# Gathering each tile of 128 edges once in the graph-attention passes, and scaling it out of place

## The diff under test

Each tile is gathered once (392 gathers instead of 416) into one of 44 ring slots, and stays there raw. Since a tile can serve two steps, the slot of a step is no longer a constant: each engine that reads the ring loads sixteen slot numbers of a group into registers. A table row now holds, in this order, the source ends of the heads and for each head its 64 features and a 1, so that scaling by the exponential also makes the denominators. VectorE scales a row out of place into one of seven rows (three in a tile of its own and four behind the ring), and into one of twelve in the last 32 steps of L1 and L2a, where the ring has free slots. ScalarE copies the source ends of the sixteen steps of a group into a small tile (sixteen ACTIVATE of 128x4 or 128x1), for which VectorE's logits wait. In L2a and L2b the tops of the segments go into the scaled row with a copy per step. SyncE watches the landings and tells ScalarE and GpSimd by a count which tiles are there and which slots are free; the loads of the bf16 one-hots of the destinations (`dsthot`) are issued by ScalarE. The fade of a block's sums is one instruction where there were two.

```diff
-        RING = {"L0": 44, "L1": 48, "L2a": 48, "L2b": 48, "L3": 48}
+        RING = {"L0": 44, "L1": 44, "L2a": 44, "L2b": 44, "L3": 48}
...
-        WIDTH = {"L0": D, "L1": D, "L2a": D, "L2b": HID, "L3": D}
-        EXTRAS = {"L1": HEADS, "L2a": 2 * HEADS, "L2b": 2, "L3": 1}
+        WIDTH = {"L0": D, "L1": SENT, "L2a": SENT, "L2b": PART, "L3": D}
+        EXTRAS = {"L1": 0, "L2a": HEADS, "L2b": 1, "L3": 1}
...
+        def wait_sent(eng, stage, k):
+
+            late = k - (STEPS - HELPED)
+            if late < 0 or stage == "L2b":
+                if k >= SENDS:
+                    eng.wait_ge(step_summed.sem, step_summed.at(stage, k - SENDS + 1))
+            elif late >= SENDS_LATE:
+                eng.wait_ge(step_summed.sem, step_summed.at(stage, k - SENDS_LATE + 1))
...
-        GATHERS = {**each_of(SUMMING, STEPS), "L0": PADDED}
+        GATHERS = {**each_of(SUMMING, PADDED), "L3": STEPS}
... (GpSimd, gather)
-                    elif k >= many:
+                    elif k >= many and stage == "L3":
                         pool.wait_ge(step_summed.sem, step_summed.at(stage, k - many + 1))
+                    elif k >= many and k % G == 0:
+                        pool.wait_ge(tiles_freed.sem, tiles_freed.at(stage, (k - many) // G + 1))
... (SyncE)
+            def relay_tiles(stage):
+
+                for q in range(QUADS):
+                    landed(sp, stage, G * q)
+                    sp.sem_inc(tiles_ready.sem, 1)
+                    m = q - BEHIND
+                    if 0 <= m < FREED:
+                        steps = sp.value_load(freeI[0:1, m:m + 1], min_val=1, max_val=STEPS)
+                        sp.wait_ge(row_scaled.sem, steps + row_scaled.at(stage, 0))
+                        sp.sem_inc(tiles_freed.sem, 1)
... (VectorE, logits)
                     elif q == 2:
-                        landed(dve, stage, GS * g)
+                        dve.wait_ge(sources_taken.sem, sources_taken.at(stage, g + 1))
                         previous(1)
-                        ins = vec.tensor_tensor(by_step(L), by_step(A), ring[:, slot:slot + GS, width:width + heads], ALU.add)
+                        ins = vec.tensor_tensor(by_step(L), by_step(A), taken(g, heads), ALU.add)
...
+                def put_tops(k):
+                    g, i = divmod(k, GS)
+                    if i == 0:
+                        dve.wait_ge(tops_put.sem, tops_put.at(stage, g + 1))
+                    wait_sent(dve, stage, k)
+                    vec.tensor_copy(sent_row(stage, k)[:, width:width + heads], tops[:, g % 2, i * heads:(i + 1) * heads])\
+                        .then_inc(tops_sent.sem, 1)
+
                 def scale(k):
-                    j = k % RING[stage]
-                    if k % GS == 0:
-                        dve.wait_ge(alphas_put.sem, alphas_put.at(stage, k // GS + 1))
+                    g, i = divmod(k, GS)
+                    if i == 0:
+                        placed[0] = load_rows(dve, g)
+                        dve.wait_ge(alphas_put.sem, alphas_put.at(stage, g + 1))
+                    if helper(stage, k) != "vector":
+                        return
+                    wait_sent(dve, stage, k)
+                    row, o = ring_row(placed[0][i])[:, heads:heads + width], sent_row(stage, k)[:, 0:width]
                     if heads > 1:
-                        z = ring[:, j, 0:width].rearrange("p (h f) -> p h f", h=heads)
-                        ins = vec.tensor_tensor(z, z, ring[:, j, width:width + heads].unsqueeze(2)
-                                                .to_broadcast([P, heads, width // heads]), ALU.mult)
+                        ins = vec.tensor_tensor(o.rearrange("p (h f) -> p h f", h=heads), row.rearrange("p (h f) -> p h f", h=heads),
+                                                alphas[:, g % 2, i * heads:(i + 1) * heads].unsqueeze(2)
+                                                .to_broadcast([P, heads, PART]), ALU.mult)
... (ScalarE)
+                def take_sources(g):
+
+                    quad = act.value_load(quadI[0:1, g:g + 1], min_val=0, max_val=QUADS - 1)
+                    placed = load_rows(act, g)
+                    if g > 1:
+                        act.wait_ge(logit_ops.sem, logit_ops.at(stage, LOGIT_OPS[stage] * (g - 1)))
+                    act.wait_ge(tiles_ready.sem, quad + tiles_ready.at(stage, 1))
+                    for i in range(GS):
+                        last = sc.activation(taken(g, heads)[:, i, :], ring_row(placed[i])[:, 0:heads], ACT.Copy)
+                    last.then_inc(sources_taken.sem, 1)
...
                 for g in range(NG):
+                    load_places(4 * g + 8)
                     spread_hots(stage, 4 * g)
                     spread_hots(stage, 4 * g + 1)
+                    load_places(4 * g + 9)
                     if g:
                         fade_open(stage, g)
                     put_alphas(stage, g)
+                    load_places(4 * g + 10)
                     spread_hots(stage, 4 * g + 2)
                     spread_hots(stage, 4 * g + 3)
+                    load_places(4 * g + 11)
+                    if g + 1 < NG:
+                        take_sources(g + 1)
```

More of the change, by code:

```diff
@@ L48 @@
 HELPED = 2 * GS
+BEHIND = 9
 SETTLED = TILES - 1 + EARLY
@@ L205, in build @@
         score = sb("score", [P, 2, GS])
+        alphas = sb("alphas", [P, 2, GS * HEADS])
+        tops = sb("tops", [P, 2, GS * HEADS])
         at = [0]
@@ L261, in build @@
         ones = sb("ones", [P, P])
-        w1, w2 = sb("w1", [P, KC, D]), sb("w2", [P, KC, D])
+        w12 = sb("w12", [P, 2 * KC * D])
+        w1, w2 = (w12[:, i * KC * D:(i + 1) * KC * D].rearrange("p (k n) -> p k n", k=KC) for i in range(2))
+        APART = 3
+        SENDS, SENDS_LATE = APART + 4, APART + 9
+        FREE_SLOT = (PADDED - 1) % RING["L1"] + 1
+        assert RING["L1"] + SENDS - APART == 48
+        assert (STEPS - HELPED - (BLOCKS - 1)) % RING["L1"] > (FREE_SLOT + SENDS_LATE - APART - 1) % 48
+        sent = w12[:, 0:APART * (SENT + HEADS)].rearrange("p (s c) -> p s c", s=APART)
         wz1, wz2 = sb("wz1", [P, KC, ZW]), sb("wz2", [P, KC, ZW])
@@ L276, in build @@
         wff1, wff2 = sb("wff1", [P, KC, FF]), sb("wff2", [P, FF // P, D])
-        dsthotF = [w[:].rearrange("p k n -> p (k n)") for w in (w1, w2)]
+        dsthotF = [w12[:, i * KC * D:(i + 1) * KC * D] for i in range(2)]
         dots = wz1
@@ L334, in build @@
         HEADS_OF = {"L1": HEADS, "L2a": HEADS, "L2b": 1, "L3": 1}
-        WIDTH = {"L0": D, "L1": D, "L2a": D, "L2b": HID, "L3": D}
-        EXTRAS = {"L1": HEADS, "L2a": 2 * HEADS, "L2b": 2, "L3": 1}
+        WIDTH = {"L0": D, "L1": SENT, "L2a": SENT, "L2b": PART, "L3": D}
+        EXTRAS = {"L1": 0, "L2a": HEADS, "L2b": 1, "L3": 1}
+        TOPPED = ("L2a", "L2b")
         LOGIT_OPS = {"L1": 5, "L2a": 3, "L2b": 3, "L3": 1}
@@ L368, in rstd_at, with by_part, acc_parts, y_parts @@
             return (gat_rstd if name == "gat" else rstd)[:, i:i + 1]
-        def by_head(table, heads):
-            return table[:, 0:BLOCKS * heads].rearrange("p (b h) -> p b h", h=heads)
+        def by_part(flat):
+            return flat.rearrange("p (h f) -> p h f", f=PART)[:, :, 0:HID]
+        def acc_parts(b):
+            return by_part(at_block(ACC, b)[:, 0:SENT])
+        def y_parts(b):
+            return by_part(at_block(Y, b)[:, BODY:BODY + SENT])
+        def ends_of(heads, which):
+            at = HEADS - heads if heads == HEADS else BODY - 2
+            return slice(at + which * heads, at + (which + 1) * heads)
+        def load_rows(eng, g):
+            _, values = nc.values_load_multi_w_load_instructions(
+                rowI[0:1, GS * g:GS * (g + 1)], engines=(eng.engine,), min_val=0, max_val=RING["L1"] - 1,
+                skip_runtime_bounds_check_because="the table was made from the steps' numbers")
+            return values
+        def sent_row(stage, k):
+            late = k - (STEPS - HELPED)
+            first, j = (RING["L1"], k % SENDS) if late < 0 or stage == "L2b" else (FREE_SLOT, late % SENDS_LATE)
+            return sent[:, j, :] if j < APART else ring[:, (first + j - APART) % 48, :]
+        def wait_sent(eng, stage, k):
+            late = k - (STEPS - HELPED)
+            if late < 0 or stage == "L2b":
[3 more added lines that the diff above has]
+                eng.wait_ge(step_summed.sem, step_summed.at(stage, k - SENDS_LATE + 1))
+            elif late < APART or FREE_SLOT + late - APART in range(RING["L1"], 48):
+                eng.wait_ge(step_summed.sem, step_summed.at(stage, STEPS - HELPED))
+            else:
+                eng.wait_ge(row_scaled.sem, row_scaled.at(stage, STEPS - HELPED))
+        def taken(g, heads):
+            return junk[:, g % 2, 3 * 64:3 * 64 + GS * heads].rearrange("p (i h) -> p i h", h=heads)
+        def ring_row(row):
+            return ring[:, bass.ds(row, 1), :].rearrange("p o c -> p (o c)")
         def load_blocks(eng, it):
@@ L454, in build @@
```

(87 more changed lines are left out.)

100 lines of the change are left out of this document (60 added, 40 removed).

## The program it belongs to

```python
# L1: four heads                                # L2a, L2b: the same with self loops, slope 0.2
z = jnp.einsum('nd,hdf->nhf', h, W)
es = jnp.einsum('nhf,hf->nh', z, a_src)
ed = jnp.einsum('nhf,hf->nh', z, a_dst)
e = jax.nn.leaky_relu(es[src] + ed[dst], SLOPE)
m = jax.ops.segment_max(e, dst, num_segments=N)
ex = jnp.exp(e - m[dst])
denom = jax.ops.segment_sum(ex, dst, num_segments=N)
alpha = ex / denom[dst]
out = jax.ops.segment_sum(alpha[:, :, None] * z[src], dst, num_segments=N)
```

## The kernel as it stood

| what | value |
|---|---|
| time, median of 3 runs | 3143.0 us (3137.03 to 3144.52) |
| the profiled execution | 3141.04 us, span 3139.2 us |
| PE, DVE, ACT, POOL busy | 72%, 63%, 44%, 71% |
| gathers from t_z (L1, L2a, L2b) | 1,248, from 630.5 to 2375.4 us |
| 700 to 1100 us (L1): DVE, ACT, POOL busy | 289.41, 158.59, 306.80 us |
| 1340 to 1740 us (L2a): the same | 290.47, 161.00, 306.40 us |
| 1900 to 2300 us (L2b): the same | 175.33, 160.88, 302.46 us |

### Profiler output for the unedited kernel

How to read it: one execution, slowest core, us unless ns; L and a number is a source line. 1 busy time by engine, 2 the same in 40 slices (tenths; PEclk the granted TensorE clock), 3 DMA queues, 4 the chain that set the end, 5 groups by cost and what they waited for, 6 DMA issues and landing times.

```text
span 3139.2 us, 45558 instructions
## 1 busy us (share of the span) xinstructions
PE 2257.2 (72%) x9551; PEld 1578.1 (50%) x9551; DVE 1992.3 (63%) x7394; ACT 1389.2 (44%) x3670; POOL 2218.0 (71%) x2445
## 2 busy tenths in 40 slices
PE   5666667947687776577767644555556799999998
PEld 3334335824354444344444444445554576666677
DVE  5665555547677767477777763444446587777777
ACT  3555555524433346343344433444443355444544
POOL 5777774577777776777777647777773677777656
PEclk8887877956867668577777765555555899999999
DMA  7666665144444442444444312222221466666511
GB/s 225 204 193 198 199 199 163 42 131 128 128 128 129 127 117 72 123 131 128 130 129 128 90 39 49 54 55 54 55 54 26 137 197 186 184 183 182 169 45 50
DMA packets 247934, 389.14 MB, mean 124 GB/s; under 512 B 58944, under 2 KB 161366, under 8 KB 247673
## 3 DMA queue, kind: packets, MB, share of 16 engines
q0 software_dynamic: 92032, 230.64, 27.8%
q1 hardware_dynamic: 155641, 155.59, 16.0%
HBM read 331.11 MB, written 54.91 MB: 123 GB/s over the span
## 4 chain that ended last, share of the span: by engine, by line
PE 45%; POOL 14%; DMA 14%; issue 11%; DVE 10%; ACT 3%; DVEq 3%; SPq 1%; POOLq 0%; ACTq 0%
PE PS L1806 21%; POOL work L690 13%; DMA work<-t_z,srcK 6%; PE PS L1860 5%; PE PS L1727 5%; DMA work<-in_x,srcTile 4%; PE PS L1698 4%; DVEq L376 2%; DMA work<-t_x,srcK 2%; DVE ACC L1323 2%; PE PS L1900 1%; PE PS L1843 1%; PE PS L1784 1%; DMA t_hot<-M 1%; DVE work L1294 1%
## 5 line engine op out<-in xcount | busy, mean ns | idle before, releaser
L1806 PE MATMUL PS<-work,M 128*128 128x260 f32 (+3 forms) x3328 | 1218.4, 487 | 475.4 <-DVE work L1294 233.0
L690 POOL DMA_INDIRECT work<-t_z,srcK x1248 | 1222.8, 980 | 406.1 <-issue 287.0
L1806 PEld LDWEIGHTS PS<-work,M 128*128 128x128 f32 x3328 | 722.5, 260 | 663.5 <-issue 523.7
L2034 ACT ACTIVATE M<-iota,dloc 128x128 f32<-128x128 f32 x1248 | 396.1, 389 | 658.8 <-PE PS L1806 535.0
L1323 DVE TENSOR_TENSOR ACC<-ACC,PS 128x260 f32 (+3 forms) x1614 | 586.8, 364 | 27.6 <-PE PS L1806 9.4
L690 POOL DMA_INDIRECT work<-t_x,srcK x416 | 394.3, 948 | 126.9 <-issue 95.1
L690 POOL DMA_INDIRECT work<-in_x,srcTile x392 | 374.3, 955 | 135.9 <-issue 81.9
L1698 PE MATMUL PS<-work,M 128*128 x832 | 315.2, 524 | 164.0 <-ACT work L1997 110.7
L1294 DVE TENSOR_TENSOR work<-work 128x256 f32<-128x256 f32 x800 | 327.5, 410 | 5.2 <-ACT work L2024 5.2
L1698 PEld LDWEIGHTS PS<-work,M 128*128 128x128 f32 x832 | 184.3, 252 | 287.7 <-issue 267.0
L1727 PE MATMUL PS<-Y,w 128*128 x832 | 266.5, 404 | 27.6 <-DVE wz L1199 20.2
(11 more groups left out here) (267 smaller groups left out, 2863.8 us busy)
## 6 DMA issues: line engine op xcount, KB each, us to landing
work<-t_dhot SPq DMA_DIRECT2D x416, 128.0 KB
t_hot<-M SPq DMA_DIRECT2D x104, 256.0 KB, 4.1
M<-t_hot SPq DMA_DIRECT2D x104, 256.0 KB, 2.9
work<-t_z,srcK POOLq DMA_INDIRECT x1248
t_dhot<-work SPq DMA_DIRECT2D x104, 128.0 KB
work<-t_edge SPq DMA_DIRECT2D x104, 64.0 KB, 3.9
work<-t_x,srcK POOLq DMA_INDIRECT x416, 3.3
t_z<-Y SPq DMA_DIRECT2D x50, 130.0 KB, 1.9
```

The costliest lines, as they stand in the source:

```text
L690: pool.indirect_dma_start(out=slots[:, j, 0:width], out_offset=None, in_=table[:, :], in_offset=bass.IndirectOffsetOnAxis(ap=sources[:, k: ...
L1806: mm(PS[k % n][:, 0:cols], M[:, k % (4 * G), :], slots_of[:, k % RING[stage], 0:cols], start=True, stop=True)\
L2034: last = sc.activation(M[:, here + i, :], iota[:], ACT.Abs, bias=dloc[:, G * c + i:G * c + i + 1], scale=-1.0)
```

## Timing with the edit

Run time went up by 1.8%.

The changed kernel took 3195.27 us (median of 8 runs, 3185.35 to 3204.05) against 3141.25 us for the kernel before in the same series (8 runs): 54.0 us slower, ratio 1.0175 with a 95% interval of 1.0159 to 1.019. The profiled executions are 63.2 us apart (spans of 3202.4 and 3139.2 us).

A forecast was written before the change was run, and what follows sets the result against it. It took GpSimd's indirect gathers as the bound before, and a loop through VectorE and ScalarE as the new one in L1 and L2a. 10 - 25 + 50 = +35 us, a little less for overlap, gave 3172 us, between 3080 and 3270.

The forecast's parts named there:

- The gain of 31 us a pass: GpSimd's gathers in L1, L2a and L2b: 24 fewer a pass at 1.31 us each save 31 us, 94 us over three.
- the forecast 20 to 30: Pass L2b: it handles 64 columns and has slack, so most of its saving arrives, -20 to -30 us.
- The loop through ScalarE: L1 and L2a: VectorE waits for sixteen ScalarE copies behind one-hots; loop 21 to 21.5 us in L1, 23 in L2a.
- +5 to +15 us forecast: Pass L1: the loop of about 21 to 21.5 us uses up the saving, +5 to +15 us over 26 groups.
- 16.4 us after VectorE's start: One group of the kernel before: ScalarE's last one-hots end 16.4 us after VectorE takes up its group; copies start after.
- 1.07 us for VectorE's register loads: VectorE, each group: loading sixteen ring places, put at 1.07 us from a like load.
- ScalarE's part: ScalarE behind its one-hots: sixteen copies at 0.2 to 0.3 us plus a register load, 4 to 5.5 us a group.
- The way to a faster kernel: Copies under 0.2 us apart, hidden behind VectorE's work; gathers bound all but L2a, about 3076 us; chance of faster 0.33.
- +52 us forecast: Pass L2a: the loop comes to 23 us a group, +2 x 26 = +52 us.
- VectorE's added 3.07 us: VectorE in L2a, each group: 1.07 us for loading ring places and an estimated 2 us for copying the tops.
- The sum: Whole kernel: L1, L2b and L2a together, 10 - 25 + 50 = +35 us, a little less for overlap, 3172 us.

## Looking back

### Why the prediction was right in its direction and too low in its size

**The main cause.** The change made the logits of each group wait for sixteen copies on ScalarE, and put these behind the exponentials, two DMA issues and two quads of one-hots of the group before. That closed a loop through VectorE, TensorE and ScalarE which is longer than the time of a group's gathers. Shown by the run that moved the copies right behind the exponentials and changed nothing else: 3092.17 us where the changed kernel took 3195.27 us. With that one move the change is 1.4% faster than the kernel before (ratio 0.9858, interval 0.9841 to 0.9875), and GpSimd's gathers are the bound again, at 19.69 us a group in L1 instead of 20.93. The two things ahead of the copies act together: with only the two DMA issues moved behind them the kernel took 3153.74 us, with only the one-hots 3174.56 us.

**The gain of 31 us a pass: right, and it was there to be had.** The forecast was that 24 gathers fewer at 1.31 us each are worth 31 us a pass if the gathers stay the bound. In L2b, where they did, the groups took 473.2 us instead of 500.4, 27.2 us less, within the forecast 20 to 30. In L1 with the copies moved it was 523.3 - 492.3 = 31.0 us.

**The loop through ScalarE: right.** The forecast named the copies waiting behind ScalarE's one-hots as what eats the saving in L1 and L2a. After the change VectorE waited 343.3 us for the copies and not once for a transfer there.

**L1 mis-sized: +5 to +15 us forecast, +28.4 us measured (22.07 us a group, not 21 to 21.5).** The term that was too small is the part of the loop ahead of the exponentials. The forecast took from one group of the kernel before that ScalarE's one-hots end 16.4 us after VectorE's start; 12.5 of these lie ahead of the exponentials (1452.59 to 1465.10). Over the whole passes of that same trace this part has a mean of 14.25 us in L1 and 14.05 in L2a, so a short group was taken for a typical one. After the change it took 14.38 us in L1. The forecast also named 1.07 us for VectorE's register loads and left them out of its figure for L1: its own terms, 16.4 + 1.07 + 4 to 5.5, make 21.5 to 23.0 us.

**ScalarE's part: the total right, by parts that cancel.** Copies and registers were put at 4 to 5.5 us behind the one-hots. In the group at 1480 us it was 3.8 us (1500.36 to 1504.19). The copies were put at 0.2 to 0.3 us each, 3.2 to 4.8 us for sixteen; they last 0.20 us but follow each other every 0.11 us, sixteen in 1.80 us. The Trainium skill, page "ScalarE: Activation LUTs", section "What ACT_TABLE_LOAD costs", gives 186 ns plus 0.833 ns an element for an ACTIVATE with immediate scale and bias and an overlap of about 93 ns back to back, an estimate of some 0.1 us from start to start; this trace's 0.11 us agrees. Ahead of the copies 1.5 to 2 us go by, where the forecast had some 0.7 to 0.8 us for registers. Left out of the sum were ScalarE's DMA issues, which the change had moved there from SyncE. An issue takes 0.33 us, and one of them waits for TensorE's picks (its products with the bf16 one-hots). With the two issues moved behind the copies, and the one-hots left in front, the kernel took 3153.74 us, some 41 us less. With the one-hots moved and the issues left in front it took 3174.56 us, as ScalarE then needed 3.43 us from the start of the first issue to the end of the second. The Trainium skill, page "DMA: Bandwidth & Descriptors", section "Anatomy of one DMA", says that a DMA's semaphore wait "happens on the issuing sequencer before dispatch"; these 3.43 us agree, with the copies standing behind them.

**The way to a faster kernel: its condition came true, its result did not.** The forecast had it that copies under 0.2 us apart would be hidden and give 3076 us. They were 0.11 us apart and the kernel was still slower, because they stand behind the issues and the one-hots. In the kernel before, with the copies added alone (behind the one-hots, without DMA issues, at fixed addresses), the time rose only to 3152.56 us, ratio 1.0051.

**L2a: +52 us forecast, +39.9 us measured (22.41 us a group, not 23).** The mechanism held; that the size came out near is in part luck. The terms named, 16.4 + 1.07 + 2 + 4 to 5.5, make 23.5 to 25 us and were put down as 23. The part ahead of the exponentials had been read 1.5 us too short, and VectorE's added 3.07 us hardly appear in it: its mean went from 14.05 to 14.36 us. Some of the added work took the place of waiting, as VectorE's wait for a small product of TensorE fell from 22.7 us in 20 groups to 13.4 us in 18. VectorE's copies of the tops take 0.176 us each in busy time, but leaving most of them out gave 3191.84 us with a range of 46 us, so how much of them reaches the end stays open.

**The joints of the passes: missing from the sum.** From the last group of a pass to the first of the next it took 95.6 and 100.4 us instead of 89.1 and 92.9, together 14.0 us, and about 8 us more came at the two ends. Some of that is the end of a pass: from the last logits of L1 to its last addition it took 44.6 us instead of 39.3. The copies' place is not the cause: in the run with the copies right behind the exponentials the joints took 98.0 and 102.4 us, and in the kernel before with the copies alone 91.5 and 92.4. No run took this apart further.

**The sum.** Forecast 3172 us, +29 on the 3143.0 us before; measured +54.0 us. L1 and the joints with the two ends are some 40 us more than forecast, L2a some 12 us less. In the trace: 28.4 + 39.9 - 27.2 + 14.0 + 8 = 63 us between the two profiled executions.

### What to carry to other kernels

When a wait for data is replaced by a small piece of work on another engine, look up what stands ahead of it in that engine's order, and draw the loop from one use to the next: the place of 1.8 us of copies was worth 103 us (3195.27 against 3092.17 us). Put the piece that others wait for first, the work with slack (here one-hots) behind it, and keep DMA issues that carry waits off an engine that is in such a loop. A saving on the bounding engine is real only up to the next loop's period, so compute that period before removing work, and from the mean of many groups: one group of the kernel before had 12.5 us ahead of the exponentials where the mean was 14.

### What the runs showed of the hardware that was not expected

TensorE's granted clock is part of the loop. Groups of L1 in the changed kernel fall into short ones of about 20 to 21 us and long ones of 23.3 us. The windows of one short and one long group, each from one logits instruction to the next (us, then busy us and instructions by engine, PEclk, DMA share, GB/s):

```profile
942.50:962.60 20.10, 13.16 (x60) 7.97 (x60) 14.88 (x50) 10.12 (x39) 13.14 (x14) 0.84 0.38 110
...
1005.60:1028.90 23.30, 19.26 (x60) 12.15 (x60) 15.08 (x50) 10.19 (x39) 14.85 (x16) 0.56 0.42 116
```

All do the same sixty matmuls; at a granted clock of 0.84 they keep TensorE busy for 13.16 us, at 0.56 for 19.26 us. The whole difference lies between VectorE's start and the exponentials, 12.63 us in the short group and 15.73 us in the long one; from there to the next start it is 7.49 and 7.57 us. In another long group (872.5 to 896.1 us, granted 0.57) TensorE's weight loads had stood idle for 4.96 us (870.35 to 875.31), and VectorE had waited for the copies until 872.53. From 876 to 886 us the clock was at 0.50, the lower level of 1.2 GHz. VectorE then waited 2.24 us for a small product of TensorE in the middle of the group:

```profile
875.31 0.50 PEld L1917 LDWEIGHTS PS<-w,M 128*128 128x128 f32 x2 [4.96 <-issue]
```

```profile
884.61 0.15 DVE L1358 COPY work<-PS 64x2 f32<-64x2 f32 x1 [2.24 <-PE PS L1894]
```

So the turn is longer where TensorE's clock was lower, with the same work in it. The Trainium skill, page "TensorE: Matmul & The Clock Gate", section "Part 1: The HAM clock gate", says that this gate follows how busy TensorE has been, half rate when idle. The rows agree in that the granted clock fell in the pause in both kinds of group: in the short one, after a pause of 5.44 us, it was at 0.50 to 0.51 from 943 to 949 us, in the long one, after 4.65 us, at 0.50 from 1009 us on. They differ in when it rose: it was at 1.00 from 949 us in the short group, and still at 0.50 at 1027 us in the long one. Why, no run shows.

The runs point the same way. The two sets of the kernel with only the DMA issues behind the copies lie some 17 us apart, the faster one at the higher granted clock, while the kernel before, bound by its gathers, shows no such sets at the same clocks. Which of the two, loop or clock, moves the other first isn't shown by that, and a higher clock was not tried by itself.
